# Mixture-of-experts convolution layer: three product buffers with one block's sums in SBUF, adjacent convolutions, and written-out first operations

**Trace summary.** How to read it: one execution, slowest core, us unless ns; L and a number is a source line. 1 busy time by engine, 2 the same in 40 slices (tenths; PEclk the granted TensorE clock), 3 DMA queues, 4 the chain that set the end, 5 groups by cost and what they waited for, 6 DMA issues and landing times.

```text
span 1770.4 us, 33482 instructions
## 1 busy us (share of the span) xinstructions
PE 1716.8 (97%) x11684; PEld 781.5 (44%) x11684; DVE 1570.5 (89%) x1460; ACT 1568.1 (89%) x1890; POOL 1309.7 (74%) x1028
## 2 busy tenths in 40 slices
PE   3799999999999999999999999999999999999997
PEld 1344444444444444444444444444444444444443
DVE  1799989999999999999989899999989989899995
ACT  4999999989999999989999999999999999888972
POOL 1878777777777778777777777778777787777772
PEclk9999999999999999999999999999999999999999
DMA  6756867767676776867667676776767668666552
GB/s 212 237 202 205 251 222 232 228 224 233 222 240 222 238 226 213 252 216 243 221 220 242 219 241 217 243 223 218 243 221 241 221 216 245 199 222 203 186 179 107
DMA packets 207672, 391.47 MB, mean 221 GB/s; under 512 B 23056, under 2 KB 154128, under 8 KB 199312
## 3 DMA queue, kind: packets, MB, share of 16 engines
q1 hardware_dynamic: 207504, 389.32, 68.6%
HBM read 185.80 MB, written 67.11 MB: 143 GB/s over the span
## 4 chain that ended last, share of the span: by engine, by line
PE 93%; DVE 2%; ACT 2%; issue 1%; DMA 1%; POOL 0%; SPq 0%; DVEq 0%; ACTq 0%; POOLq 0%
PE mm L915 25%; PE mm L903 25%; PE mm L837 24%; PE mm L851 13%; PE mm L875 6%; DVE acc L765 2%; DMA x_sum<-x 1%; ACT prod L630 1%; ACT h L603 0%; DMA sel<-experts 0%; PE mm L933 0%; PE mm L924 0%; ACT h L653 0%; DVE x_d L791 0%; ACT x_sum L572 0%
## 5 line engine op out<-in xcount | busy, mean ns | idle before, releaser
L446 POOL TENSOR_TENSOR part_sum<-part_sum,prod 128x1008 f32<-128x1008 f32 (+3 forms) x512 | 1191.0, 2326 | 384.9 <-ACT prod L630 359.4
L765 DVE SCALAR_TENSOR_TENSOR acc<-h,sel,acc 128x1008 f32<-128x1008 f32 (+3 forms) x1024 | 1248.4, 1259 | 17.0 <-ACT h L603 7.0
L630 ACT ACTIVATE prod<-h,sel 128x1008 f32<-128x1008 f32 (+3 forms) x512 | 569.2, 1126 | 0.0
L837 PE MATMUL mm<-x_d,sel 128*128 128x512 f32 x1024 | 485.4, 598 | 21.0 <-DMA sel<-experts 11.8
L903 PE MATMUL mm<-h,proj_w 128*128 128x512 f32 x1024 | 458.2, 600 | 4.1 <-ACT h L653 3.0
L837 PEld LDWEIGHTS mm<-x_d,sel 128*128 128x128 f32 x1024 | 195.7, 192 | 268.4 <-issue 211.9
L603 ACT ACTIVATE h<-mm,sel 128x1024 f32<-128x1024 f32 x192 | 231.0, 1203 | 84.0 <-PE mm L837 83.9
L903 PEld LDWEIGHTS mm<-h,proj_w 128*128 128x128 f32 x1024 | 189.8, 190 | 235.4 <-issue 232.8
L915 PE MATMUL mm<-out_s,pw_s 128*128 128x512 f32 x512 | 248.2, 607 | 6.6 <-ACT out_s L679 4.2
L915 PE MATMUL mm<-out_d,pw_s 128*128 128x512 f32 x512 | 241.4, 594 | 0.0
L653 ACT ACTIVATE h<-acc,sel 128x1024 f32<-128x1024 f32 x128 | 153.9, 1202 | 13.9 <-DVE acc L765 13.9
(11 more groups left out here) (65 smaller groups left out, 867.0 us busy)
## 6 DMA issues: line engine op xcount, KB each, us to landing
x_slot<-xs SPq DMA_DIRECT2D x64, 1056.0 KB, 5.6
h_slot<-h_rows SPq DMA_DIRECT2D x512, 132.0 KB, 2.6
x_sum<-x SPq DMA_DIRECT2D x64, 512.0 KB, 6.8
x_d<-x SPq DMA_DIRECT2D x64, 512.0 KB, 4.3
h<-conv_out SPq DMA_DIRECT2D x256, 128.0 KB, 2.5
h2s<-sconv_out SPq DMA_DIRECT2D x256, 128.0 KB, 2.0
x_res<-x SPq DMA_DIRECT2D x64, 512.0 KB, 3.8
out<-x_res SPq DMA_DIRECT2D x64, 512.0 KB, 3.0
```

What stands on the lines that cost most here:

```text
L446: nc.gpsimd.tensor_tensor(total, total, prod[:, (n - 1) % PRODS, rows, x0:x1], ALU.add).then_inc(pool_add, 1)
L630: nc.scalar.activation(dst[:, r0 - ROWS * c:r1 - ROWS * c, x0:x1], h[:, POOL_BLOCK, r0 + dy:r1 + dy, x0 + dx:x1 + dx], ACT.Copy, scale=wei ...
L765: nc.vector.scalar_tensor_tensor(dst, src, w, dst, ALU.mult, ALU.add).then_inc(dve_tap[b], 1)
L837: mmul = nc.tensor.matmul(ps[:, HALF * n:HALF * (n + 1)], weights(par, b // 2, X_EXP + P * (b % 2), P), x_d[:, par, ROWS * c + ROWS // 2 * ...
```

**Old kernel.**

- median of three runs: 1772.0 us
- the profiled execution's own time: 1772.22 us
- its span: 1770.4 us
- busy TensorE / VectorE / ScalarE / GpSimd: 97% / 89% / 89% / 74%
- the chain that ended last: TensorE 93%, VectorE 2%, ScalarE 2%
- VectorE taps (L765): 1024 of 1259 ns on average, 1248.4 us
- small matmuls of block 3's convolution, 200 to 1600 us: 3392, 64 to a chunk
- from 1690 to 1771 us: TensorE busy 65.22 of 81 us
- DMA: 391.47 MB, mean 221 GB/s
- granted TensorE clock: 0.995 of full speed

**Task.**

```python
# shared: depthwise 3x3, then 1x1
h = silu(dwconv3(x_s, sw_dw) * s1 + b1)
out_s = silu(conv1x1(h, sw_pw) * s2 + b2)
# router
g = silu(mean(x_d, axis=(2, 3)) @ rw1.T + rb1)
probs = softmax(g @ rw2.T + rb2)
gate = top-2 of 4 probs, zero elsewhere
# expert: 128 -> 256 -> depthwise 3x3 -> 128
h = silu(conv1x1(x_d, we) * s1 + b1)
h = silu(dwconv3(h, wd) * s2 + b2)
h = conv1x1(h, wp) * s3 + b3
expert = h + x_d
out_d = sum over experts of gate * expert
out = conv1x1(concat(out_s, out_d), pw) * bn_s + bn_b + x
```

**Modification.** PSUM holds four buffers of 1024 columns. Before, two were the sums of blocks 0 and 1 and two the products' ring; after, block 1's sums lie in SBUF, and the ring has three. Block 1's taps (`tap(k, 1, t)`) so read both of their tensors from SBUF and write to SBUF. TensorE's list has the shared convolution right before block 3's. All engines' orders are new, with larger lags on the other engines, and each engine first runs a written-out list, then its per-chunk order without what the list had. The channel sums of chunks 0 to 7 are taken from the ring `x_d`, and their separate loads fall away. The two expert tables are fetched and awaited one by one, and a tap or product waits for the next chunk's hidden rows only from tap 6 on (the first that reads below), not from tap 0 or 1.

```diff
+BELOW = 6
 PRODS = 3
+BUFFERS = 3
-PE_ORDER = (("expand", 0, 2), ("final", 0, -1), ("expand", 3, 3), ("sconv", 1), ("final", 1, -1), ("expand", 2, 3),
+PE_ORDER = (("expand", 0, 2), ("final", 0, -1), ("expand", 3, 3), ("final", 1, -1), ("expand", 2, 3), ("sconv", 1),
             ("conv", 1), ("router", 9), ("logit", 8), ("proj", 0), ("expand", 1, 3), ("spw", 0))
+DVE_ORDER = (("tap", 1, 3, 3), ("invert", 1, 7), ("final", 0, 1), ("tap", 1, 4, 3), ("final", 1, 1),
+             ("tap", 1, 5, 3), ("tap", 0, 1, 3), ("compare", 10), ("tap", 1, 6, 3), ("tap", 0, 2, 3),
...
+PE_FIRST = (("router", 3), ("logit", 3), ("router", 7), ("expand", 2, 0), ("expand", 3, 0), ("expand", 0, 0),
+            ("expand", 2, 1), ("expand", 1, 0), ("expand", 0, 1), ("expand", 3, 1), ("expand", 2, 2),
...
+SP_FIRST = (("load_xd", 0), ("load_xd", 1), ("load_xd", 2), ("load_xd", 3), ("load_stat", 0), ("load_xd", 4),
+            ("load_xd", 5), ("load_xd", 6), ("load_xd", 7), ("load_res", 0), ("load_res", 1), ("load_sum", 8),
+            ("load_sum", 9), ("fetch", 1, 3), ("fetch", 0, 3), ("load_slots", 0), ("fill_slots", 0),
...
+def program(first, order):
+    yield from first
+    done, lags = set(first), [item[-1] for item in order]
+    for k in range(-max(lags), STEPS - min(lags)):
+        for *name, lag in order:
+            c = k + lag
+            if not 0 <= c < STEPS or (*name, c) in done or name[0] in ROUTER and not last_chunk(c):
+                continue
+            if name[0] not in AHEAD or not guest(name[0], c):
+                yield (*name, c)
...
-    return {g: (n % 2, order[n - 2] if n >= 2 else None) for n, g in enumerate(order)}
+    order = [("bias", 0), *program(PE_FIRST, PE_ORDER)]
+    return {g: (n % BUFFERS, order[n - BUFFERS] if n >= BUFFERS else None) for n, g in enumerate(order)}
...
-        acc = [ctx.enter_context(nc.psum_tensor(f"acc{s}", [P, ROWS, W], F32)) for s in range(2)]
-        mm = [ctx.enter_context(nc.psum_tensor(f"mm{s}", [P, PX], F32)) for s in range(2)]
+        acc = [ctx.enter_context(nc.psum_tensor("acc0", [P, ROWS, W], F32)), sb("acc1", [ROWS, W])]
+        mm = [ctx.enter_context(nc.psum_tensor(f"mm{s}", [P, PX], F32)) for s in range(BUFFERS)]
...
             def load_sum(k):
+                if k < PAIR:
+                    return
...
             def sum_x(k):
-                act.wait_ge(xsum_in[k % 2], per_two(k))
+                src = x_sum[:, k % 2]
+                c = k % CHUNKS
+                if k < PAIR:
+                    src = x_d[:, k // CHUNKS, ROWS * c:ROWS * (c + 1), :].rearrange("p y w -> p (y w)")
+                    act.wait_ge(xd_in[k // CHUNKS][c], 16)
+                else:
+                    act.wait_ge(xsum_in[k % 2], per_two(k - PAIR))
...
-                if t == 1:
-                    later = k + 1 if c < CHUNKS - 1 else k
-                    dve.wait_ge(act_h[b], later + 1)
+                if t == BELOW and c < CHUNKS - 1:
+                    dve.wait_ge(act_h[b], k + 2)
```

More of the change, by code:

```diff
@@ L96 @@
[L96 to L108, removed]
@@ L109 @@
-SP_ORDER = (("unshuffle_conv", 1), ("unshuffle_sconv", 1), ("load_res", 1), ("store", 0, 0), ("load_slots", 3),
-            ("fetch", 8), ("load_sum", 11), ("store", 1, -2), ("fill_slots", 3), ("load_xd", 6))
+ACT_ORDER = (("shared_hidden", 2, 3), ("conv", 1, 3), ("shared_hidden", 3, 3), ("prod", 6, 3), ("conv", 2, 3),
+             ("conv", 3, 3), ("expert", 1, 3), ("expand", 1, 5), ("shared_out", 2), ("prod", 7, 3), ("prod", 8, 3),
+             ("prod", 0, 4), ("expand", 0, 5), ("prod", 1, 4), ("sum", 12), ("expert", 0, 3), ("expand", 3, 6),
+             ("prod", 2, 4), ("expert", 2, 3), ("center", 0, 4), ("expand", 2, 6), ("prod", 3, 4),
+             ("shared_hidden", 0, 4), ("prod", 4, 4), ("shared_hidden", 1, 4), ("silu", 11), ("hidden", 12),
+             ("prod", 5, 4), ("conv", 0, 4))
@@ new lines @@
+DVE_ORDER = (("tap", 1, 3, 3), ("invert", 1, 7), ("final", 0, 1), ("tap", 1, 4, 3), ("final", 1, 1),
+             ("tap", 1, 5, 3), ("tap", 0, 1, 3), ("compare", 10), ("tap", 1, 6, 3), ("tap", 0, 2, 3),
+             ("tap", 1, 7, 3), ("tap", 0, 3, 3), ("invert", 0, 9), ("tap", 1, 8, 3), ("proj", 1, 2),
+             ("tap", 0, 4, 3), ("proj", 0, 2), ("tap", 0, 5, 3), ("tap", 1, 0, 4), ("tap", 0, 6, 3),
+             ("tap", 1, 1, 4), ("tap", 0, 7, 3), ("tap", 1, 2, 4), ("tap", 0, 8, 3))
+POOL_ORDER = (("route", 26, 7), ("route", 14, 9), ("route", 19, 8), ("add", 4, 3), ("route", 27, 7),
+              ("route", 3, 10), ("add", 5, 3), ("route", 20, 8), ("route", 28, 7), ("add", 6, 3), ("add", 7, 3),
+              ("route", 15, 9), ("route", 29, 7), ("route", 4, 10), ("route", 5, 10), ("route", 6, 10),
+              ("route", 7, 10), ("route", 8, 10), ("route", 9, 10), ("route", 10, 10), ("add", 8, 3),
+              ("route", 16, 9), ("route", 21, 8), ("route", 30, 7), ("route", 17, 9), ("add", 1, 4),
+              ("route", 18, 9), ("route", 22, 8), ("route", 31, 7), ("route", 23, 8), ("add", 2, 4),
+              ("route", 11, 10), ("route", 12, 10), ("route", 13, 10), ("route", 0, 11), ("route", 24, 8),
+              ("route", 1, 11), ("add", 3, 4), ("route", 2, 11), ("route", 25, 8))
@@ new lines @@
+SP_ORDER = (("store", 1, -1), ("unshuffle_conv", 2), ("unshuffle_sconv", 2), ("fetch", 0, 9), ("fetch", 1, 9),
+            ("load_slots", 4), ("store", 0, 1), ("load_res", 2), ("load_xd", 7), ("load_sum", 12),
+            ("fill_slots", 4))
+PE_FIRST = (("router", 3), ("logit", 3), ("router", 7), ("expand", 2, 0), ("expand", 3, 0), ("expand", 0, 0),
+            ("expand", 2, 1), ("expand", 1, 0), ("expand", 0, 1), ("expand", 3, 1), ("expand", 2, 2),
+            ("expand", 0, 2), ("expand", 3, 2), ("expand", 1, 1), ("sconv", 0), ("expand", 0, 3), ("expand", 3, 3),
+            ("expand", 1, 2), ("logit", 7), ("conv", 0), ("expand", 1, 3), ("expand", 2, 3), ("spw", 0),
+            ("sconv", 1), ("conv", 1), ("proj", 0), ("expand", 3, 4), ("final", 1, 0), ("expand", 0, 4),
+            ("expand", 2, 4), ("final", 0, 0), ("spw", 1), ("expand", 1, 4), ("proj", 1), ("conv", 2),
+            ("expand", 2, 5), ("sconv", 2), ("final", 1, 1), ("final", 0, 1), ("expand", 3, 5))
@@ new lines @@
+ACT_FIRST = (("sum", 0), ("sum", 1), ("sum", 2), ("sum", 3), ("hidden", 3), ("sum", 4), ("sum", 5), ("sum", 6),
+             ("sum", 7), ("sum", 8), ("hidden", 7), ("silu", 3), ("sum", 9), ("expand", 2, 0), ("prod", 0, 0),
+             ("expand", 3, 0), ("prod", 1, 0), ("expand", 0, 0), ("center", 0, 0), ("expand", 2, 1),
+             ("expand", 1, 0), ("prod", 2, 0), ("expand", 0, 1), ("expand", 3, 1), ("prod", 3, 0),
+             ("expand", 2, 2), ("prod", 4, 0), ("expand", 0, 2), ("expand", 3, 2), ("prod", 5, 0),
+             ("shared_hidden", 0, 0), ("prod", 6, 0), ("shared_hidden", 1, 0), ("expand", 1, 1),
+             ("shared_hidden", 2, 0), ("expert", 0, 0), ("shared_hidden", 3, 0), ("expand", 0, 3),
+             ("expand", 3, 3), ("center", 0, 1), ("prod", 7, 0), ("conv", 0, 0), ("expand", 1, 2), ("conv", 1, 0),
+             ("expert", 1, 0), ("conv", 2, 0), ("prod", 8, 0), ("conv", 3, 0), ("prod", 0, 1), ("expand", 1, 3),
+             ("prod", 1, 1), ("expand", 2, 3), ("expert", 2, 0), ("shared_out", 0), ("prod", 2, 1), ("conv", 0, 1),
+             ("shared_hidden", 0, 1), ("conv", 1, 1), ("shared_hidden", 1, 1), ("prod", 3, 1), ("conv", 2, 1),
+             ("shared_hidden", 2, 1), ("silu", 7), ("prod", 4, 1), ("shared_hidden", 3, 1), ("conv", 3, 1),
+             ("prod", 5, 1), ("expert", 0, 1), ("prod", 6, 1), ("center", 0, 2), ("expand", 3, 4), ("prod", 7, 1),
+             ("expert", 1, 1), ("expand", 0, 4), ("prod", 8, 1), ("sum", 10), ("prod", 0, 2), ("expand", 2, 4),
+             ("prod", 1, 2), ("expert", 2, 1), ("prod", 2, 2), ("shared_out", 1), ("prod", 3, 2), ("sum", 11),
+             ("prod", 4, 2), ("expand", 1, 4), ("prod", 5, 2), ("prod", 6, 2), ("conv", 0, 2), ("conv", 1, 2),
+             ("conv", 2, 2), ("prod", 7, 2), ("conv", 3, 2), ("expert", 1, 2), ("prod", 8, 2),
+             ("shared_hidden", 0, 2), ("expand", 2, 5), ("shared_hidden", 1, 2), ("prod", 0, 3),
+             ("shared_hidden", 2, 2), ("prod", 1, 3), ("shared_hidden", 3, 2), ("expert", 0, 2), ("expert", 2, 2),
+             ("prod", 2, 3), ("expand", 3, 5), ("prod", 3, 3), ("center", 0, 3), ("prod", 4, 3),
+             ("shared_hidden", 0, 3))
@@ new lines @@
+DVE_FIRST = (("compare", 3), ("invert", 0, 3), ("tap", 0, 1, 0), ("tap", 0, 2, 0), ("tap", 1, 0, 0),
+             ("tap", 0, 3, 0), ("tap", 1, 1, 0), ("tap", 0, 4, 0), ("invert", 1, 3), ("tap", 1, 2, 0),
+             ("tap", 0, 5, 0), ("tap", 1, 3, 0), ("tap", 0, 6, 0), ("tap", 0, 7, 0), ("tap", 0, 8, 0),
+             ("tap", 1, 4, 0), ("tap", 1, 5, 0), ("tap", 1, 6, 0), ("tap", 1, 7, 0), ("tap", 1, 8, 0),
+             ("tap", 0, 1, 1), ("compare", 7), ("tap", 0, 2, 1), ("tap", 0, 3, 1), ("tap", 1, 0, 1),
```

(197 more changed lines are left out.)

7 lines of the change are left out of this document (removed).

**After the run.** The edit cost 17.5% of the run time.

The changed kernel takes 2081.8 us (2080.93 to 2083.92, 4 runs) against 1772.12 us before: a ratio of 1.175 (95% interval 1.173 to 1.177), 310 us slower. The profiled execution has a span of 2079.2 us.

What follows compares the result with a forecast made beforehand. The prediction took TensorE's own instruction stream to bound the kernel: 1772 us less 12 for adjacent convolutions and 8 at the start gave 1752 us, range 1738 to 1890.

Steps and rivals of the forecast that it cites:

- TensorE's own stream: Middle of the kernel: TensorE never stops, 26.4 us per chunk, so its instruction stream sets the time; VectorE has 8% spare.
- the strongest way to slower: Block 1's taps and GpSimd's adds exclude each other: 30.7 us per chunk, about 2047 us; slower overall given 0.43.
- GpSimd's spare 23%: Mild contention between taps and adds: GpSimd's spare time would absorb it if GpSimd were held up; VectorE's 8% hardly would.
- adjacent convolutions: TensorE, every chunk: two convolutions side by side share one pair of borders, saving 0.19 us times 64 chunks, 12 us.
- 8 us come back at the start: First 90 us, TensorE idle for 38: fewer loads and fill-ordered lists give back an estimated 8 us.
- none in the tail: End of the kernel: the tail, with 16 us idle, keeps its shape, so nothing is gained.
- the third buffer: Products' ring, middle of the kernel: a third buffer alone buys nothing, since TensorE has no wait left to remove.

**Why the prediction was wrong.**

The main cause of the 310 us is a collision between VectorE and GpSimd over reading SBUF. In each of the 64 chunks (16 rows of an image) VectorE makes eight taps for block 0 (ScalarE makes the first of its nine) and nine for block 1. A tap multiplies the hidden tensor in SBUF by a weight; all but block 1's first also add to the block's sum. Once block 1's sums lie in SBUF, eight of its taps per chunk read two tensors from SBUF, and such a tap and a GpSimd add that reads SBUF do not run at the same time: whichever came later waits until the other is done. Block 1's taps averaged 2205 ns in the steady part and up to 3252, and all 330 that started during an add ended 1.00 to 1.09 us after it; block 0's, with their sum in PSUM, stayed at 1251 ns beside the same adds. The average of all 1024 taps that add rose from 1259 to 1728 ns. Sixteen such taps per chunk at 0.47 us more are 7.5 us; VectorE had been busy for about 24.5 of each 26.6 us, so it had 2.2 us to give and became the engine that sets the pace, at 31.6 us per chunk.

The runs bear this out. The kernel before with only these sums moved to SBUF took 2375.6 us. The changed kernel with GpSimd's adds cut to one row of sixteen took 1728.8 us, with taps of 1263 ns that still read SBUF twice; with the adds turned into memsets, which write as much and read nothing, it took 1727.9 us. And the kernel before with adds cut to one row stayed at 1771.4 us, so the short adds alone bring nothing there.

The Trainium skill (SBUF — State Buffer, Who interferes with whom) says that a "DVE instruction with two SBUF inputs contends with a GpSimd instruction that reads SBUF", "not with one that only writes it"; DVE is VectorE. It calls the shared ports between the two engines an exclusive lock. All of this agrees here: 3.23 us for a tap that came 0.09 us behind an add of 2.33 us, and no loss for the taps with two tensors beside memsets.

Step by step:

- That in the middle of the kernel TensorE's own stream sets the time, since VectorE has 8% to spare. This was right for the kernel before, and it is the step that failed for the kernel after: the sum took VectorE's 1.26 us per tap over to an instruction with other operands. The 8% were the margin to measure against. The collision asked for 7.5 us of a chunk's 26.6, or 28%.
- That the strongest way to slower was this collision: taps and adds in turn, 30.7 us per chunk and about 2047 us. The mechanism was right and the size near (31.6 us and 2081.8 us). The 2047 us started from 26.4 us per chunk, which was 1400 us over 53 convolutions counted in them; from start to start a chunk took 26.64 us before, and with that the same 30.7 us give 2032 us. What failed was the weight. The collision was put at less than even, and the stated range ended at 1890 us, below the collision's own price. The trace before could not have shown it, because no large VectorE instruction of its steady part reads two tensors from SBUF; silence of that kind is no evidence against a rule.
- That GpSimd's spare 23% would absorb a mild form if GpSimd were the one held up. Both engines were held up. GpSimd was busy for 26.2 us per chunk instead of 20.5: its adds grew by 165 ns each, and more of it came from small routing instructions, many of which rose from 0.20 to about 1.2 us. It still had room. VectorE rose from 24.5 to 31.5 us per chunk and had none.
- That adjacent convolutions save 0.19 us per chunk, 12 us in all. The mechanism holds, and the size was too small. In the changed kernel with short adds a chunk takes 26.29 us (40 chunks from 406.02 to 1457.69) against 26.64 us before, 0.35 us or 22 us in all. The missed part is inside the convolutions: standing alone, each takes 1.89 us from start to start, but the first of a pair takes 1.75 and the second 1.86. The borders in front of and behind the convolutions had been counted, the one at their own end had not. The Trainium skill (TensorEngine Tiling (Array Packing), Key Properties) says that a change of the tiling mode drains TensorE. The rows agree: in the kernel before, four full-size matmuls take 1.81 or 1.82 us next to a convolution of small tiles and 1.72 us elsewhere.
- That 8 us come back at the start and none in the tail. The start gave about 10: in the changed kernel with short adds TensorE was busy for 62.7 of the first 90 us, before for 51.6, and lost 1.4 us of that up to 200 us. The tail gave about 10 too, which was forecast as nothing: in the last 81 us TensorE idled 9.3 us instead of 15.8, and the granted clock there was 1.00 instead of 0.93 of full speed (a last expert product of 8.80 us before, 7.03 us now). 22, 10 and 10 are 42 of the 43 us measured.
- That the third buffer for TensorE's products alone buys nothing, since no wait is left to remove. This was not tested by itself. The pair put next to each other in the kernel before, with two buffers and nearly the old orders, took 1913.1 us, since TensorE then waits for drains. So the pair needs the third buffer, the new orders or both; which is open.

**What to carry to other kernels.**

Before moving an accumulator from PSUM to SBUF, look at who else reads SBUF: here a VectorE instruction that reads two tensors from there took turns with the GpSimd instructions that read SBUF, in either order. Add the busy times of the two kinds per period (here 8 x 1.26 and 8 x 2.33 us, and some 2 us of small ones) and compare with the period: 30.7 us was more than 26.6, and the kernel came out at 31.6 us whatever the move made room for. And price a border between kinds of matmuls by whole periods, from a start to the same start some chunks on, not by the gaps that are seen beside it.

**What the runs showed of the hardware beyond what was expected.**

- The first tap of block 1, a `tensor_scalar` from SBUF to SBUF in float32, took 748 ns for 1024 columns in the changed kernel with memsets, where it took 1287 ns with PSUM as its target. In the changed kernel itself it ranged from 737 to 1827 ns, so it too waits for adds, although it reads only one tensor: at most 0.74 us in the 25 cases without an add beside it, 1.79 to 1.83 us in the 25 with one. With its target in PSUM it kept its 1287 ns beside an add each time. A write seems to hold it up too, unlike the taps that read two tensors: in the changed kernel with memsets the only first tap that met a memset started 0.04 us into it, took 1443 ns and ended 0.55 us past the memset's end, as first taps behind an add do. That is a single case. The source line's answer in the steady stretch of these two kernels, memsets first:

```profile
L829 DVE TENSOR_SCALAR acc<-h,sel x54: 745/748/752, 207.3 to 1599.8; 128x1024 f32<-128x1024 f32 x54
```

```profile
L830 DVE TENSOR_SCALAR acc<-h,sel x50: 737/1264/1827, 220.6 to 1769.2; 128x1024 f32<-128x1024 f32 x50
```

- Small GpSimd instructions pay most in proportion: 0.20 us became about 1.17 us for 4 to 12 elements, when they met a tap.
- The same one-line move cost 604 us with the old orders and two buffers, and 353 us with the new orders and three. The schedule decides how far the delay of one engine spreads.
